# Two cross attentions of a decoder rewritten: one exponential, values as 32-column weights

### What does this kernel compute?

```python
x = _layernorm(x + _L0_attn_ref(x, ...))
x = _layernorm(x + _L0_xattn_ref(x, ctx_1024, mask_BxSxS2_bf0, ...))   # cross0
x = _layernorm(x + _L0_ffn_ref(x, ...))
x = _layernorm(x + _L1_attn_ref(x))
x = _layernorm(x + _L1_xattn_ref(x, ctx_1024, ctx_1024, ...))          # cross1
x = _layernorm(x + _L1_ffn_ref(x, ...))
```

```python
q = heads(tgt @ Wq + bq) / sqrt(8); k = heads(memory @ Wk + bk); v = heads(memory @ Wv + bv)
scores = jnp.where(mask, NEG_INF, einsum('bhqd,bhkd->bhqk', q, k))
ctx = einsum('bhqk,bhkd->bhqd', softmax(scores), v)
return ctx @ Wo + bo
```

### What does the change do?

`attention_pass` and its ordered list go; `cross_attention_pass` stands in its place for both cross attentions. The projections, the split of q and k, the scores with queries on partitions, the maximum and the steps behind the output weights compute the same as before. What differs:

- The maximum enters the scores with keys on partitions as the stationary operand against an identity: in cross1 the bf16 maximum itself, read with a step of zero over 128 columns; in cross0 POOL first makes `less`, mask plus negated maximum, for each unit (128x512, bf16). The selection matrices, the split, turn and copy of the maximum and the second mask matmul are gone.
- One exponential, in fp32. `low_weights` is gone, and so is the low part of v.
- `attend` has the fp32 values of a head as the stationary operand, padded from 8 values and the ones to 32 columns, and the fp32 exponential as 128 moving columns. The four heads of a unit write four 32-partition groups of one PSUM tile. For each row ACT copies that tile, PE turns it back with four fp32 transposes, and DVE divides from there.
- Each engine runs its own loop over slots, with steps set a fixed number of slots apart; the scores run three slots ahead, the items of a quad start 18 slots ahead of its first unit. The k spread is four DMAs for each k item, so 16 smaller ones for each quad. The set-up waits for each weight alone.

```diff
+def cross_attention_pass(nc, tag, src, ctx_src, mask_src, dst, w, k, scale):
...
+    ITEMS = ("ctxT", "k0", "k1", "k2", "k3", "xT", "q0", "q1", "q2", "q3", "v")
...
+    ITEM_SLOT = (-18, -17, -16, -14, -13, -11, -10, -8, -7, -5, -4)
...
+    LA = 3
+    NB = 4
...
+            addmask = many("addmask", 2, [P, QUAD, P], BF16)
+            less = many("less", NB, [P, HU, P], BF16)
...
+        negmax = many("negmax", NB, [P, HU], F32 if masked else BF16)
+        pt = many("pt", 3, [P, HU * P])
+        turned = many("turned", 2, [P, UNITS * P])
+        recip, att = many("recip", 2, [P, H]), many("att", 2, [P, H, DH])
...
+        FIRST, LAST = ITEM_SLOT[0], NU + 6
+        slot_items = {16 * n + at: (n, m) for n in range(NQUAD) for m, at in enumerate(ITEM_SLOT)}
...
+                    if ITEMS[m][0] == "k":
+                        g = m - 1
+                        if n < 2:
+                            sp.wait_ge(s_kzero, 2)
+                        sp.wait_ge(s_low, highs_before(n, m) + 1)
+                        wait(sp, s_ST, 16 * (n - 1))
+                        for j in range(HU):
+                            sp.dma_start(kblock[n % 2][32 * j:32 * j + 32, g, :, j, :], krows[32 * j:32 * j + 32, g])\
+                              .then_inc(s_kb[n % 2][g], 16)
...
-                        mm = nc.tensor.matmul(o, sel[r:r + nr, g // 2 if own else g, j, :],
-                                              maxT[bb % 2][r:r + nr, :], start=False, stop=True,
...
-                        mm = three(o, a, l, hv, lv, True, True)
...
+            def scores_turned(u):
+                n, b, g = u // 16, u // 4 % 4, u % 4
+                if masked:
+                    pe.wait_ge(s_less, u + 1)
+                else:
+                    pe.wait_ge(s_max, u + 1)
+                wait(pe, s_exp, u - 1)
+                for j in range(HU):
+                    o = stp[u % 2][:, j * P:(j + 1) * P]
+                    shift = less[u % NB][:, j, :] if masked else negmax[u % NB][:, j:j + 1].to_broadcast([P, P])
+                    nc.tensor.matmul(o, shift, identb[:], start=True, stop=False, skip_group_check=True)
+                    mm = nc.tensor.matmul(o, kblock[n % 2][:, g, b, j, :], q[n % 2][:, g, b * S:(b + 1) * S],
+                                          start=False, stop=True, skip_group_check=True)
+                mm.then_inc(s_ST, 1)
+            def attend(u):
+                row, n, b, g = u // 4, u // 16, u // 4 % 4, u % 4
+                if u == 0:
+                    pe.wait_ge(s_ones, 2)
+                if b == 0 and g == 0:
+                    pe.wait_ge(s_v, n + 1)
+                pe.wait_ge(s_exp, u + 1)
+                if g == 0:
+                    wait(pe, s_ev, row)
+                for j in range(HU):
+                    mm = nc.tensor.matmul(avp[W * j:W * j + W, g * P:(g + 1) * P], v[n % 2][:, b, 4 * g + j, :],
+                                          pt[u % 3][:, j * P:(j + 1) * P], start=True, stop=True, skip_group_check=True)
+                mm.then_inc(s_AV, 1)
+            def turn_back(row):
+                pe.wait_ge(s_ev, row + 1)
+                wait(pe, s_y, row)
+                for g in range(UNITS):
+                    mm = nc.tensor.transpose(msc[:, g * P:(g + 1) * P], turned[row % 2][:, g * P:(g + 1) * P], ident[:])
+                mm.then_inc(s_T4, 1)
+            def turn_att(row):
+                pe.wait_ge(s_att, row + 1)
+                nc.tensor.transpose(msc[:, 0:P], att[row % 2][:].rearrange("p h d -> p (h d)"), ident[:]).then_inc(s_aT, 1)
+            def out(row):
+                if row == 0:
+                    pe.wait_ge(s_wl, split_of("o"))
+                pe.wait_ge(s_al, row + 1)
+                three(msc[:, P:2 * P], attTh[row % 2][:], attTl[row % 2][:], wh["o"][:], wl["o"][:]).then_inc(s_O, 1)
...
+            for t in range(FIRST, LAST + 3):
+                if row_at(t, 2) is not None:
+                    attend(t - 2)
+                if 0 <= t + LA < NU:
+                    scores(t + LA)
+                if t in slot_items:
+                    item(*slot_items[t])
...
+                if 0 <= t < NU:
+                    scores_turned(t)
+                if 0 <= t - 1 < NU and (t - 1) % UNITS:
+                    attend(t - 1)
+                for late, step in ((5, turn_back), (6, turn_att), (7, out)):
+                    row = row_at(t, late)
+                    if row is not None:
+                        step(row)
...
-                    nc.scalar.activation(ph[g][:], stp[g % 2][:], ACT.Exp, scale=scale)
-                    nc.scalar.activation(pf[g % 2][:], stp[g % 2][:], ACT.Exp, scale=scale).then_inc(s_exp, 1)
...
+            def exp(u):
+                act.wait_ge(s_ST, u + 1)
+                wait(act, s_AV, u - 2)
+                nc.scalar.activation(pt[u % 3][:], stp[u % 2][:], ACT.Exp, scale=scale).then_inc(s_exp, 1)
+            def attended(row):
+                act.wait_ge(s_AV, UNITS * (row + 1))
+                wait(act, s_T4, row - 1)
+                nc.scalar.copy(turned[row % 2][:], avp[:]).then_inc(s_ev, 1)
...
+                nc.gpsimd.memset(kblock[i][:].rearrange("p c b j t -> p (c b j t)"), 0.0).then_inc(s_kzero, 1)
+                nc.gpsimd.memset(v[i][:, :, :, DH + 1:W], 0.0)
+                nc.gpsimd.memset(v[i][:, :, :, DH:DH + 1], 1.0).then_inc(s_ones, 1)
...
+                pool.wait_ge(s_mask, n + 1)
+                pool.wait_ge(s_max, u + 1)
+                wait(pool, s_ST, u - NB + 1)
+                nc.gpsimd.tensor_tensor(less[u % NB][:], addmask[n % 2][:, b, :].unsqueeze(1).to_broadcast([P, HU, P]),
+                                        negmax[u % NB][:].unsqueeze(2).to_broadcast([P, HU, P]), ALU.add)\
+                    .then_inc(s_less, 1)
...
+            def root(row):
+                pool.wait_ge(s_mv, row + 1)
+                nc.gpsimd.tensor_scalar(veps[:], mv[row % 2][:, 1:2], LN_EPS, None, ALU.add).then_inc(s_rstd, 1)
+                pool.wait_ge(s_rstd, 2 * row + 1)
+                nc.gpsimd.tensor_tensor(rstd[:], veps[:], expo[:, 0:1], ALU.pow).then_inc(s_rstd, 1)
...
+                row = row_at(t, 8)
+                if row is not None:
+                    root(row)
+                if masked and 0 <= t + LA - 1 < NU:
+                    less_max(t + LA - 1)
...
+                dve.wait_ge(s_T4, row + 1)
+                got = msc[:].rearrange("p (h d) -> p h d", d=W)
+                nc.vector.reciprocal(recip[i][:], got[:, :, DH]).then_inc(s_rec, 1)
+                dve.wait_ge(s_rec, row + 1)
+                wait(dve, s_aT, row - 1)
+                nc.vector.tensor_tensor(att[i][:], got[:, :, 0:DH], recip[i][:].unsqueeze(2).to_broadcast([P, H, DH]),
+                                        ALU.mult).then_inc(s_att, 1)
...
     own_attention_pass(nc, "own", a["x"], x1, group("own_"), k)
-    attention_pass(nc, "cross0", x1, x2, group("cross0_"), k | {"sel": k["sel_cross"]}, ctx_src=a["ctx"],
-                   mask_src=a["mask"], scale=cross)
+    cross_attention_pass(nc, "cross0", x1, a["ctx"], a["mask"], x2, group("cross0_"), k, cross)
...
-    attention_pass(nc, "cross1", x4, x5, group("cross1_"), k | {"sel": k["sel_cross"]}, ctx_src=a["ctx"], scale=cross)
+    cross_attention_pass(nc, "cross1", x4, a["ctx"], None, x5, group("cross1_"), k, cross)
```

More of the change, by code:

```diff
@@ L235, in numbered @@
[L235 to L254 removed]
+        avp, msc = ps("attended"), ps("misc")
@@ L256, in wait, with highs_before, split_of, row_at @@
+        def highs_before(n, m):
+            return LOWS * n + m
+        def split_of(name):
+            return names.index(name) + 1
+        def row_at(t, late):
+            row, rest = divmod(t - late, UNITS)
+            return row if rest == 0 and 0 <= row < B else None
         def wait(eng, s, value):
-            if not (isinstance(value, int) and value <= 0):
+            if value > 0:
                 eng.wait_ge(s, value)
-        def low_weights(eng, ops, unit, g):
-            eng.wait_ge(s_exp, unit + 1)
-            wait(eng, s_av, unit - 3)
-            ops.tensor_tensor(pl[g][:], pf[g % 2][:], ph[g][:], ALU.subtract).then_inc(s_plow, 1)
@@ L267, in hold_late @@
-        def hold_late(eng, s, value, held):
-            if not (isinstance(value, int) and value <= 0):
-                hold(eng, s, value, held)
-        def place(g, j):
-            return 64 * (g % 2), 64, 4 * (g // 2) + j
-        def seat(g):
-            return 2 * (g % 2) + g // 2 if own else g
         block = ctx.enter_context(nc.Block())
@@ L364, in _ @@
+            for i in range(NXO):
+                sp.wait_ge(s_out[i], 16 * (B // NXO))
         @block.tensor
         def _(pe):
[L367 to L374 removed]
@@ new lines, in scores @@
+            def scores(u):
+                n, b, g = u // 16, u // 4 % 4, u % 4
+                if u == 0:
+                    pe.wait_ge(s_late, 16 * 4)
+                if b == 0:
```

(48 more changed lines are left out.)

854 lines of the change are left out of this document (228 added, 626 removed).

### What does the profiler show before the change?

The page is one execution under the profiler, slowest core; times in us unless marked ns, Lnnn a source line. Parts: engine busy times, 40 slices in busy tenths (PEclk is TensorE's granted clock), DMA queues, the critical chain, the costliest instruction groups (busy, mean ns, idle before and its releaser), DMA issues. The chain is left out here.

```text
span 2000.5 us, 38458 instructions
## 1 busy us (share of the span) xinstructions
PE 1325.9 (66%) x13213; PEld 983.8 (49%) x13332; DVE 1157.7 (58%) x2836; ACT 894.5 (45%) x2497; POOL 887.3 (44%) x1026
## 2 busy tenths in 40 slices
PE   5999999999938888884423888005267777751460
PEld 2666666667714555553312787005145555540360
DVE  6666666665337887885721454345456766627244
ACT  2666666666725666662201333004156666623220
POOL 4666666656332222223373000761345666643316
PEclk9999999999968998996556999557578888865685
DMA  4221222111021112102411222222211111044222
GB/s 173 82 74 71 77 74 79 68 68 63 7 61 31 31 30 51 32 19 84 146 72 52 65 70 57 58 65 75 68 35 29 29 50 29 20 144 141 65 64 74
DMA packets 181617, 129.37 MB, mean 65 GB/s; under 512 B 57267, under 2 KB 151901, under 8 KB 181300
## 3 DMA queue, kind: packets, MB, share of 16 engines
q1 hardware_dynamic: 175284, 114.69, 18.8%
q0 software_dynamic: 6144, 12.22, 2.0%
HBM read 51.68 MB, written 33.55 MB: 43 GB/s over the span
## 5 line engine op out<-in xcount | busy, mean ns | idle before, releaser
L1124 POOL TENSOR_TENSOR own_pn<-own_p,own_recip 128x512 f32<-128x512 f32 x128 | 133.0, 1039 | 185.8 <-DVE own_recip L1173 185.8
L1619 POOL DMA_INDIRECT mix_got<-results,mix_fetch x96 | 95.2, 991 | 266.3 <-DMA results<-mix_yo 239.0
L741 DVE TENSOR_REDUCE cross_negmax<-cross_scores 128x4 f32<-128x512 f32 x256 | 173.8, 679 | 37.0 <-PE cross_scores L449 36.6
L265 POOL TENSOR_TENSOR cross_pl<-cross_pf,cross_ph 128x512 f16<-128x512 f32 x128 | 147.5, 1155 | 89.8 <-ACT cross_pf L576 89.4
L1083 ACT ACTIVATE own_p<-own_scores,own_negmax 128x128 f32<-128x128 f32 x512 | 181.7, 374 | 5.2 <-DVE own_negmax L1179 5.2
L575 ACT ACTIVATE cross_ph<-cross_scoresT 128x512 f16<-128x512 f32 x256 | 152.8, 597 | 64.1 <-PE cross_scoresT L491 54.2
L489 PE MATMUL cross_scoresT<-cross_qk,cross_kblock 128*128 128x128 f16 x1024 | 162.6, 238 | 3.9 <-issue 1.1
L491 PE MATMUL cross_scoresT<-cross_maxT,cross_sel 128*128 128x128 bf16 x1024 | 162.2, 238 | 0.0
L978 PE MATMUL own_scores<-own_k,own_q 64*128 64x128 f32 x1024 | 147.9, 285 | 12.3 <-issue 6.5
L576 ACT ACTIVATE cross_pf<-cross_scoresT 128x512 f32<-128x512 f32 x256 | 152.7, 597 | 0.0
L1076 ACT COPY own_pt<-own_turned 128x512 f32<-128x512 f32 x128 | 74.9, 585 | 168.9 <-PE own_turned L987 168.9
(11 more groups left out here) (283 smaller groups left out, 4348.1 us busy)
## 6 DMA issues: line engine op xcount, KB each, us to landing
own_swapped<-own_crossed SPq DMA_DIRECT2D x256, 128.0 KB, 2.0
mix_stage<-in_mix_w SPq DMA_DIRECT2D x48, 256.0 KB, 4.2
cross_kblock<-cross_krows SPq DMA_DIRECT2D x64, 128.0 KB, 3.3
slots<-mix_blank SPq DMA_DIRECT2D x14, 512.0 KB, 6.1
mix_xg<-slots SPq DMA_DIRECT2D x56, 128.0 KB, 2.3
results<-mix_yo SPq DMA_DIRECT2D x56, 128.0 KB, 1.8
cross_xin<-after SPq DMA_DIRECT2D x16, 256.0 KB, 3.2
cross_cin<-in_ctx SPq DMA_DIRECT2D x16, 256.0 KB, 3.5
```

The lines of the kernel that those rows point to most:

```text
L265: ops.tensor_tensor(pl[g][:], pf[g % 2][:], ph[g][:], ALU.subtract).then_inc(s_plow, 1)
L741: nc.vector.tensor_reduce(negmax[bb % 2][:, HU * seat(g):HU * seat(g) + HU], scp[g % 2][:].rearrange("p (h t) -> p h t", h=HU), AX.X, ALU. ...
L1124: nc.gpsimd.tensor_tensor(pn[i][:], p[i][:], recip[i][:].unsqueeze(2).to_broadcast([P, HU, P]), ALU.mult)\
```

### How long did it take before?

| | us |
|---|---|
| median of 3 runs (lowest, highest) | 1996.22 (1986.47, 1997.43) |
| the profiled execution's own time | 2002.27 |
| its span, first to last instruction | 2000.5 |
| busy PE, DVE, ACT, POOL in the span | 1325.9, 1157.7, 894.5, 887.3 |

### Did it help?

Change in run time: -7.9%.

The changed kernel takes 1837.47 us, median of 4 runs (1834.46 to 1837.92), against 1996.83 for the kernel before beside it; the ratio is 0.9207 [0.9177, 0.9237]. The forecast was 1827 in a range of 1790 to 1912: the result lies inside, 10 us above the forecast. The profiled execution took 1837.92, with a span of 1836.1.

The account below looks back on a forecast made before the run. PE, in order, was taken to wait 9 and 15 us of each cross0 and cross1 quad. Passes of 296 for 372 and 268 for 361 gain 169: 2002.3 - 169 = 1833, less 6 for the median, 1827 us; range 1790 to 1912.

Parts of the forecast that it names:

- The gain is not work removed from PE but waits removed from before it: Both cross passes: PE's work grows by 0.3 and 3.7 us a quad, but its waits of 9 and 15 us shrink.
- attend: A unit's products on PE: four tiles at once, 0.22 + 0.23 = 0.45 us, against 0.31 before; called the largest unknown.
- The 0.28 for the two steps: Alternative estimate for the tiled products, from 2.38 times for three column tiles: 0.28 instead of 0.22, total 1843 us.
- Step-zero weights: scoresT in cross1: weights read with step zero taken to cost 0 extra; at worst +0.22 us a unit, 28 in all.
- less: POOL's mask plus negated maximum for each unit of cross0: between 1.04 and 1.16 us, taken as 1.1.
- opening: Start of each cross pass to its first exponential: from 50 us to near 32, bounds 28 and 40.
- end: End of each cross pass, after its units: stays at 11 us, ten short steps in sequence as before.
- the slower rival: The granted clock falls to 0.62 in the passes, where PE is the bound: 2120 us; chance 0.03.
- I let PE reach 0.95 of its work: Units of both passes: PE's work divided by 0.95 gives 253 us in cross0 and 225 in cross1.
- 30.9 and 27.5 a quad: PE's predicted work in us for each quad (16 units) of cross0 and of cross1 after the change.
- DVE's load in cross0: DVE's busy time for each unit of cross0: 2.07 us becomes about 1.36, under PE's 1.93.
- the 169: Forecast gain of both passes in us: cross0 296 for 372, cross1 268 for 361.

Follow-up runs that it names:

- e2: The changed kernel with a unit's scores and maximum computed in the slot that uses them instead of three slots ahead, same instructions; 2254.59 us.
- e4: The changed kernel with the old products in both passes: two exponentials, their difference `pl`, nine-column matmuls; 1930.97 us, ratio 0.9702.
- e3: The kernel before, with the low part of the exponentials (`pl` and its products) left out and its hand-written order kept; 1934.54 us.
- e9: The changed kernel with DVE's row steps (division, low part, sum, normalizing) moved ahead of the slot's maximum; 1813.74 us, ratio 0.9092.
- e10: e9 with the turns of the context and of x also one slot earlier; 1805.92 us, ratio 0.9049.
- e7: e4 with the first unit of each row multiplied a slot later; 1922.95 us in a single run.
- e8: The changed kernel with row steps behind the division a slot later, context and x turns a slot earlier, and e7's old products in cross1; 1820.24 us.
- e11: e10 in cross0; in cross1 the old products in e7's form with e10's order and moves; 1831.67 us, ratio 0.9182.

### Why was the prediction right, and where it was off?

- **What bounds it.** "The gain is not work removed from PE but waits removed from before it" is shown: with identical instructions e2 loses more than the whole gain, and e4's cross1 has 79 of 85 us with PE's old products. In cross0, what PE waited for in e4 was DVE's work (47 of its 52 us). e3 says that the leaner chain alone is worth 57.
- **attend** was sized by the number of tiles side by side in the earlier trace rows, and it measured 0.45, as taken (the second four start 0.13 after the first and not 0.11, the sum is the same). The 0.28 for the two steps, estimated from the figure for three tiles in the Trainium skill (TensorE: Matmul & The Clock Gate, section "Part 3: Packing small matmuls — row/col tiling"), would have made 0.51 of it; the trace does not bear that out.
- **Step-zero weights** at 0, **`less`** between 1.04 and 1.16 (1.04), the **opening** at 32 (30.8 and 30.6) and the **end** at 11 (10.5 and 10.4) held. That the items go on when the second clearing ends is on the timeline of the opening:

```profile
564.02 6.94 POOL L396 MEMSET cross_kblock<- 128x8192 f16 x1
...
567.33 3.71 DVE L524 COPY cross_vbias_b<-cross_vbias 128x128 f32<-128x128 f32 x1
567.67 3.38 DVE L465 SCALAR_TENSOR_TENSOR cross_krows<-cross_proj,cross_bias,cross_high 128x512 f16<-128x512 f32 x2
```

POOL's clearing ends at 570.96, DVE's copy and the two steps behind it at 571.04 and 571.05. It is the copy that stands: two such steps ahead of it, at 565.19 and 566.47, took their 0.75 each under the same clearing.

- **The clock** stood at 1.00 in both middles; the slower rival did not come. e2 shows that it was no empty one: 0.68 in cross0 once PE waits.
- **The step that failed** is a term's size: "I let PE reach 0.95 of its work". By the prediction's own work of 30.9 and 27.5 a quad, units 2.08 and 1.93 apart are 0.93 and 0.89 of it. For cross0 that made 255.8 for 253, for cross1 235.3 for 225: 13 us over, of which openings and ends gave back 4. The reason given for it, that "each step stands at least a slot behind what it waits for", counts slots alone; within the slot, DVE works off a maximum that is not yet urgent ahead of a division that is. e9 shows this, for with the order turned PE reaches 0.95 (2.03) and 0.93 (1.85), and with the two items in e10 0.98 and 0.96.
- **DVE's load in cross0** was sized too low beside it: 1.36 a unit, where 155.48 us in 200, at 2.08 a unit, are 1.62. The normalizing (0.87 for 0.34) is 0.13 of that, which the prediction names but does not add; the rest stays open. It is still under PE's, so the sum did not feel it directly.
- **Luck.** That the forecast was no more than 10 us low is in part chance: the passes gave 9 us less than the 169, the 4.8 us from outside of them come from stages that the change does not touch (cross0 starts anywhere between 554.65 and 559.91 in the runs here), and the 6 us by which the median stood under the profiled execution before were 0.5 after.

### What carries over to other kernels?

When a change takes waits from before an in-order engine, price that engine's work from start-to-start distances, and then look inside a slot: on each engine that feeds it, what is needed soonest has to stand first, since a step that is a whole slot early can still be late behind one that is three slots early. Give a late step a better place before more distance: distance holds its buffers longer, and one shared tile hands the wait on. Where the step already stands first, distance is what is left: of the four kernels whose cross1 is of that form (e4, e7, e8, e11), only e8 has it at the turn of the result, and it is the fastest (it differs from each of the others in something else as well). A wait that an edit was to remove may only have moved: look for it in the next trace before reading the time. And time the parts of a change by pass: the same new products gave all of the gain in one and almost none in the other.

### What did the runs show of the hardware?

In e4 DVE's `pl` (two inputs in SBUF) and POOL's `less` hold each other up, and in both rows shown here one of the two keeps its own time. Timeline of e4, cut at two places:

```profile
642.64 1.58 POOL L454 TENSOR_TENSOR cross_less<-cross_addmask,cross_negmax 128x512 bf16<-128x512 bf16 x1
642.64 0.68 DVE L161 TENSOR_TENSOR cross_pl<-cross_pf,cross_ph 128x512 f16<-128x512 f32 x1
...
650.79 1.04 POOL L454 TENSOR_TENSOR cross_less<-cross_addmask,cross_negmax 128x512 bf16<-128x512 bf16 x1
651.03 1.35 DVE L161 TENSOR_TENSOR cross_pl<-cross_pf,cross_ph 128x512 f16<-128x512 f32 x1
```

At 642.64 the two start together, `pl` keeps its 0.68 and `less` takes 1.58 for 1.04; at 651.03 `less`, begun before, keeps its 1.04 and `pl` takes 1.35, the 0.80 to the end of `less` and some 0.55 of its own. The means of 858 and 1242 are mixtures of such cases. The Trainium skill (SBUF — State Buffer, section "Who interferes with whom") says of such a pair that the later one is blocked for the whole of the earlier; these rows agree but for 0.13 us, by which the later one ends sooner than that. In the changed kernel the normalizing, which has one tile as input, is longer beside `less` as well: 873 ns on average in cross0, where all 24 in 620 to 820 meet a `less` begun before them and end 0.08 us after it. In cross1 it takes 0.34 us where POOL does nothing and 0.99 to 1.00 in the 6 of 22 that meet POOL's `xres`.
